# A bf16 scratch copy of the attention output, and the head of the next tile ahead of the retention step

**Trace summary.** How to read it: one execution, slowest core, us unless ns; L and a number is a source line. 1 busy time by engine, 2 the same in 40 slices (tenths; PEclk the granted TensorE clock), 3 DMA queues, 4 the chain that set the end, 5 groups by cost and what they waited for, 6 DMA issues and landing times. The chain is left out here.

```text
span 10039.5 us, 77052 instructions; the slowest of 8 cores (9902.7 to 10039.5 us)
## 1 busy us (share of the span) xinstructions
PE 4136.3 (41%) x21732; PEld 2118.0 (21%) x21732; DVE 4204.2 (42%) x6912; ACT 1185.6 (12%) x2333; POOL 2674.5 (27%) x1398
## 2 busy tenths in 40 slices
PE   4315555555446656662111111111111056666665
PEld 4213333333322222220000000010000022222222
DVE  0014444444312222224777767767777622222222
ACT  0002222222211111110000000000000000000000
POOL 0002222212200000003665655666656600000000
PEclk9756666666678878885555555555555576666667
DMA  5450000000031211122000000000000022222222
GB/s 133 81 140 18 26 26 26 26 26 26 9 66 60 72 62 49 49 64 47 9 9 17 9 9 9 9 16 10 9 9 9 26 108 84 85 89 91 92 93 79
DMA packets 153935, 470.12 MB, mean 47 GB/s; under 512 B 36953, under 2 KB 86233, under 8 KB 130993
## 3 DMA queue, kind: packets, MB, share of 16 engines
q0 software_dynamic: 62752, 237.45, 8.7%
q1 hardware_dynamic: 85970, 218.30, 6.1%
q10 hardware_dynamic: 4800, 9.44, 0.3%
HBM read 408.73 MB, written 107.22 MB: 51 GB/s over the span
## 5 line engine op out<-in xcount | busy, mean ns | idle before, releaser
L2025 PE MATMUL pb<-he_bf,we_sb 128*128 128x512 bf16 x4096 | 1042.3, 426 | 41.5 <-DVE he_bf L2010 41.5
L1777 POOL TENSOR_TENSOR av3g<-av3g,prod3g 128x1024 f32<-128x1024 f32 x256 | 694.9, 2714 | 37.3 <-POOL prod3g L1770 0.9
L1402 PE MATMUL pb<-xt,winp_sb 128*128 128x512 bf16 x2816 | 623.1, 385 | 106.8 <-DVE xt L1393 103.4
L1770 POOL TENSOR_TENSOR prod3g<-attw,kvtm 128x1024 bf16<-128x1024 bf16 x256 | 646.2, 2524 | 37.3 <-POOL av3g L1762 0.4
L1730 POOL TENSOR_TENSOR prod3g<-qtm,kvtm 128x1024 bf16<-128x1024 bf16 x128 | 347.9, 2718 | 873.2 <-DVE att L1735 831.7
L2025 PEld LDWEIGHTS pb<-he_bf,we_sb 128*128 128x128 bf16 x4096 | 436.7, 107 | 646.5 <-issue 523.0
L1770 DVE TENSOR_TENSOR prod<-attw,kvtm 128x1024 bf16<-128x1024 bf16 x192 | 560.3, 2918 | 20.1
L1777 DVE TENSOR_TENSOR av<-av,prod 128x1024 f32<-128x1024 f32 x192 | 530.3, 2762 | 21.1 <-DVE prod L1770 1.4
L2010 DVE TENSOR_TENSOR he_bf<-min_bf,gb 128x512 bf16<-128x512 bf16 x512 | 217.7, 425 | 726.8 <-PE pb L2025 578.4
L2017 POOL DMA_DIRECT2D we_sb<-webf_s x56 | 29.7, 530 | 1806.1 <-PE pb L2025 1806.1
L1422 POOL DMA_DIRECT2D woutb<-woutbf_s x64 | 33.9, 529 | 1695.5 <-PE pb L1435 1459.1
(11 more groups left out here) (430 smaller groups left out, 7869.5 us busy)
## 6 DMA issues: line engine op xcount, KB each, us to landing
we_sb<-webf_s POOLq DMA_DIRECT2D x64, 2048.0 KB, 8.1
woutb<-woutbf_s POOLq DMA_DIRECT2D x64, 704.0 KB, 5.1
stage<-fWe POOLq DMA_DIRECT2D x8, 2048.0 KB, 14.7
webf_s<-stage SPq DMA_DIRECT2D x8, 2048.0 KB, 7.3
xfm_s<-x_fm SPq DMA_DIRECT2D x16, 1024.0 KB, 3.9
xb_s<-xb1t SPq DMA_DIRECT2D x16, 1024.0 KB, 4.7
xb<-xb_s SPq DMA_DIRECT2D x16, 1024.0 KB
xfc<-xfm_s SPq DMA_DIRECT2D x128, 128.0 KB
```

The lines of the kernel that those rows point to most:

```text
L1402: mmg([(lambda e, j=j, ug=ug, kc=kc, bank=bank: e.matmul(bank[:, 0:TT2], winv[:, kc, 256 * j + 128 * ug:256 * j + 128 * (ug + 1)], xt2v[:, ...
L1770: eng(lambda e, g=g, kvb=kvb, pr=pr: e.tensor_tensor(out=pr[:].rearrange("p (h d) -> p h d", d=HD), in0=attw[:].rearrange("p (h g) -> p h ...
L1777: eng(lambda e, pr=pr, acc=acc: e.tensor_add(out=acc[:], in0=acc[:], in1=pr[:]), rd=(pk, ak), wr=(ak,))
L2025: hev=hev: e.matmul(pb[oc][:, 0:512], wevv[:, kc, 128 * oc:128 * (oc + 1)], hev[:, kc, :], start=(x == 0 and kc == 0), stop=(x == 7 and kc ...
```

**Starting point.**

| | before |
|---|---|
| time, median of 2 runs | 9987.71 us (9954.51 to 10020.9) |
| the profiled execution, its own time | 10041.08 us |
| its span, slowest core (core 1) | 10039.5 us |
| spans of all cores | 9902.7 to 10039.5 us |
| PE busy | 4136.3 us (41%) |
| DVE (VectorE) busy | 4204.2 us (42%) |
| POOL (GpSimd) busy | 2674.5 us (27%) |
| ACT (ScalarE) busy | 1185.6 us (12%) |
| loads of x in stage 1, first and last issue | 664.5 and 2468.0 us |
| loads of xb1 in stage 2, first and last issue | 2902.7 and 4366.5 us |
| last x1c of stage 2 | 4563.3 us |

**Computes.**

```python
h = _layernorm(x) * (1 + ca) + sa
x = x + ga * attn(h)
# inside attn (input x is h):
xn = _ln(x, norm1_w, norm1_b)
q, k, v = xn @ wq + bq, xn @ wk + bk, xn @ wv + bv      # 16 heads of 64
ret = ((q k^T) * hd ** -0.5 * Dmat) v                    # causal decay, per head
gn = groupnorm(ret) * gn_w + gn_b
h = silu(xn @ wg + bg) * gn @ wo + bo
x = x + h                                                # "xb1" in the kernel
x2 = _ln(x, norm2_w, norm2_b)
u, g = split(x2 @ w_in + b_in)                           # 2730 wide, padded to 2816
x = x + (silu(u) * g @ w_out + b_out)
```

**Change tried.** Three things change. In stage 1 head1 becomes an ordinary function and runs whole before tailD of the tile before. Stage 1 also stores a second, bf16 copy of xb1, through GpSimd's queue, which converts. Stage 2 loads that copy into xb_bf, drops the cast and the f32 buffer of 4096 columns, uses bf16 for the statistics and the normalisation, and loads the f32 values of xb1 for the residual in pieces, one output block at a time, into two small buffers.

```diff
-        def head1_gen(t):
+        def head1(t):
...
-        def tailD(t, gA=None):
+        def tailD(t):
             for b in range(2):
                 for jp in range(4):
                     retp(b, jp)
-                    if gA is not None:
-                        for _ in range(5):
-                            next(gA, None)
...
             op("sync", lambda e, t=t: e.dma_start(out=xb1_s[t], in_=xb1t[:]),
                waits=c.dep_waits(("xb1",), ()), incs=[(sds, 16)])
             c.register(("xb1",), (), sds)
+            op("gpsimd", lambda e, t=t: e.dma_start(out=xb1b_s[t], in_=xb1t[:]),
+               waits=c.dep_waits(("xb1",), ()), incs=[(S["dgb1"], 16)])
+            c.register(("xb1",), (), S["dgb1"])
...
         for t in range(NT1):
-            gA = head1_gen(t + 1) if t + 1 < NT1 else None
+            if t + 1 < NT1:
+                head1(t + 1)
             if t > 0:
-                tailD(t - 1, gA)
-            if gA is not None:
-                for _ in gA:
-                    pass
+                tailD(t - 1)
...
-    xb12 = sb("xb12", [128, NCH * TT2], F32, p2s)
+    xbc0 = sb("xbc0", [128, TT2], F32, p2s)
+    xbc1 = sb("xbc1", [128, TT2], F32, p2s)
...
                 op("sync", lambda e, t=t, f=f: e.dma_start(
-                    out=xb4v[:, f], in_=xb1_s[2 * t + f].rearrange(
+                    out=xb4v[:, f], in_=xb1b_s[2 * t + f].rearrange(
                         "p (c t) -> p c t", t=TT)),
-                    waits=c.dep_waits((), ("xb1",)), incs=[(sdh, 16)])
-                c.register((), ("xb1",), sdh)
-            A_(lambda e: e.activation(out=xbsq[:], in_=xb12[:], func=AF.Square),
-               rd=("xb1",), wr=("s_",))
-            V(lambda e: e.tensor_copy(out=xb_bf[:], in_=xb12[:]), rd=("xb1",), wr=("xbbf",))
+                    waits=c.dep_waits((), ("xbbf",)), incs=[(sdh, 16)])
+                c.register((), ("xbbf",), sdh)
+            A_(lambda e: e.activation(out=xbsq[:], in_=xb_bf[:], func=AF.Square),
+               rd=("xbbf",), wr=("s_",))
...
                         in_=xfm_s[2 * t + f][:, TT * oc:TT * (oc + 1)]),
                         waits=c.dep_waits((), (xfk,)), incs=[(sdh, 16)])
                     c.register((), (xfk,), sdh)
+                    op("sync", lambda e, t=t, f=f, oc=oc, xbc=xbc: e.dma_start(
+                        out=xbc[:, TT * f:TT * (f + 1)],
+                        in_=xb1_s[2 * t + f][:, TT * oc:TT * (oc + 1)]),
+                        waits=c.dep_waits((), (xbk,)), incs=[(sdh, 16)])
+                    c.register((), (xbk,), sdh)
...
-                    scalar=fm("b_out")[:, oc:oc + 1], in1=xbv[:, oc, :],
-                    op0=ALU.add, op1=ALU.add), rd=(slot, "xb1"), wr=("hm2",))
+                    scalar=fm("b_out")[:, oc:oc + 1], in1=xbc[:],
+                    op0=ALU.add, op1=ALU.add), rd=(slot, xbk), wr=("hm2",))
```

More of the change, by code:

```diff
@@ L242, in build @@
     xb1_s = dsc("xb1_s", [NT, 128, NCH * TT])
+    xb1b_s = dsc("xb1b_s", [NT, 128, NCH * TT], BF16)
     x1_s = dsc("x1_s", [NT, 128, NCH * TT])
@@ L260, in build @@
     S["dgb2"] = ctx.sem("dgb2")
+    S["dgb1"] = ctx.sem("dgb1")
     big = contextlib.ExitStack()
@@ L720, in head1_gen @@
                     waits=c.dep_waits((), (xk,)), incs=[(sdh, 16)])
-                yield
                 c.register((), (xk,), sdh)
@@ L1189, in p1 @@
         NT1 = NTILES or NT
-        for _ in head1_gen(0):
-            pass
+        head1(0)
         for _ in headB_gen(0):
@@ L1217, in p1 @@
         op("sync", lambda e: e.nop(), waits=[w(sds), (S["dsA1"], S["dsA1"].c)])
+        op("gpsimd", lambda e: e.nop(), waits=[(S["dgb1"], S["dgb1"].c)])
         op("vector", lambda e: e.nop(), waits=[w(sv)])
@@ L1266, in p2 @@
         rowt2 = x1c0
-        xbv = xb12[:].rearrange("p (c t) -> p c t", t=TT2)
+        xbv = xb_bf[:].rearrange("p (c t) -> p c t", t=TT2)
         xt2v = xt2[:].rearrange("p (c t) -> p c t", t=TT2)
         sv3 = s_bf[:].rearrange("p (c t) -> p c t", t=TT2)
-        xb4v = xb12[:].rearrange("p (c f t) -> p f c t", f=2, t=TT)
+        xb4v = xb_bf[:].rearrange("p (c f t) -> p f c t", f=2, t=TT)
         V = lambda emit, rd=(), wr=(), ww=(): op("vector", emit, waits=list(ww),
@@ L1391, in p2 @@
                 V(lambda e, kc=kc: e.tensor_sub(out=hm2[:], in0=xbv[:, kc, :],
-                  in1=pb[3][:, 0:TT2]), rd=("xb1", "s6"), wr=("hm2",))
+                  in1=pb[3][:, 0:TT2]), rd=("xbbf", "s6"), wr=("hm2",))
                 V(lambda e, kc=kc: e.scalar_tensor_tensor(
@@ L1421, in p2 @@
                 xfk = "xf0" if oc % 2 == 0 else "xf1"
+                xbc = xbc0 if oc % 2 == 0 else xbc1
+                xbk = "xbc0" if oc % 2 == 0 else "xbc1"
                 op("gpsimd", lambda e, oc=oc, wb_=wb_: e.dma_start(
@@ L1438, in p2 @@
                     rd=("s_", wk_), wr=(slot,))
-                V(lambda e, oc=oc, bank=bank: e.scalar_tensor_tensor(
+                V(lambda e, oc=oc, bank=bank, xbc=xbc: e.scalar_tensor_tensor(
                     out=hm2[:], in0=bank[:, 0:TT2],
-                    scalar=fm("b_out")[:, oc:oc + 1], in1=xbv[:, oc, :],
-                    op0=ALU.add, op1=ALU.add), rd=(slot, "xb1"), wr=("hm2",))
+                    scalar=fm("b_out")[:, oc:oc + 1], in1=xbc[:],
+                    op0=ALU.add, op1=ALU.add), rd=(slot, xbk), wr=("hm2",))
                 x1c = x1c0 if oc % 2 == 0 else x1c1
```

**After the run.** Run time went up by 3.8%.

The changed kernel takes 10442.23 us (median of 11 runs, 10302.84 to 10489.26) against 10021.06 us (median of 10) for the kernel before. The ratio is 1.038, 95% interval 1.0312 to 1.0448: slower by 3.8%. The forecast was 10430 us.

The account below looks back on a forecast made before the run. The prediction took stage 2 to be bound by SyncE's serial chain of awaited transfers in the loop over eight output blocks. Its terms: 9988 + 375 - 30 + 100 = about 10430 us, range 10310 to 10530.

Parts of the forecast that it names:

- The main cause: Stage 2 output-block loop: two added loads lengthen SyncE's serial chain and hm waits for them, 6.7 us x 56 = 375 us.
- The tile's start: Stage 2, start of each tile: halved load saves 3 to 4 us, removed cast nothing; about 30 us in eight tiles.
- The head of the next tile ahead of the retention step: Stage 1: head1 put ahead of tailD exposes about 9 us, 7 net in 14 tiles, 100 us added.
- The added bf16 store "costs little": Stage 1: the extra bf16 store goes out on an idle queue and costs little; no figure given.
- The rival: Stages 1 and 2: added loads overlap, head1 hides, only the halved load counts; about 9960 us (within 2%: 5%).

**Why the prediction was right.**

The changed kernel took 10442 us where 10430 was forecast, 3.8% more than before (interval 3.1 to 4.5%). The mechanism was right; that the two figures lie 12 us apart is partly luck. The forecast added 442 us to the kernel before, while 3.8% is about 380 us, and the stages together grew by 404 us in the profiled executions.

**The main cause.** In the loop over output blocks of stage 2 SyncE issues each load only when the load before has landed, all on one semaphore, and the loop is bound by that chain and not by its matmuls (6.53 us of a turn of 15.17). The change put two more loads of 128 KB into every turn, and the first vector operation of a block behind the last of them. A turn grew from 10.62 to 16.41 us, 56 times 5.79 = 324 us of the roughly 400 by which the two changed stages grew. Two runs show it. With the two loads left out a turn took 10.77 us and the whole was 0.5% above before (interval 0.0 to 1.0%), with the growth of stage 1 still in it. With the loads kept and only their waiting for one another undone, by semaphores of their own, a turn took 12.27 us: 4.14 of the 5.79 us went with the waits, at equal bytes. Of the 1.65 that stayed 0.99 is hm, which still stands behind the loads.

**Its size was a little too high.** The forecast was 6.7 us per turn and 375 us in all, by 5.8 for the loads and 0.9 for hm. All loads of a turn measured 6.54 us before and 11.83 after, so the two cost 5.29; hm cost 0.93; and the second store followed the first 0.45 us sooner (2.33 in place of 2.78). The two stores are 3.1 to 3.8 us apart in the mean when a load of the next weights is in flight between them and 2.0 to 2.1 when none is, and that was so in 331 of the 448 turns before and in 64 after. The forecast took no account of it. The price of the loads was read from one tile of one core, where from the first issue to x1c are 5.89 us in the mean; the 5.5 us that it gives for one turn are 5.68 in the rows that it names. The whole term was 51 us too high.

**The tile's start.** Forecast: the halved load saves 3 to 4 us, the removed cast nothing, 30 us in all. With the two added loads left out the time between block loops was 131.4 us in place of 134.8, which is 28 us in eight tiles, and in the changed kernel the statistics still waited for Square, the operation on ScalarE that they need, at 3.62 us. Right.

**The head of the next tile ahead of the retention step.** Head1 loads and transposes the next tile and makes its sums. Forecast: run whole and ahead it exposes 9 us, 7 net, 14 times, 100 us. Done alone in the kernel before it cost 95.8 us in stage 1 and 1.0% of the whole (0.5 to 1.5%). VectorE starts the retention step 8.0 us later, the step itself is 1.7 us shorter without the steps between (33.5 us against 35.2), and a tile takes 6.6 us more, 93 us in 14 tiles (core 5, means of 13). Right, in mechanism and in size.

**The added bf16 store "costs little".** Nearly so: it cost 15.4 us in stage 1 beside the interleaved head and 2 to 5 beside the one run ahead. It is the term that was put at nothing without a row to show it.

**The rival.** It had the added loads overlap, and head1 hide while VectorE finishes h_fm, the normalised tile. Neither happens: the loads are issued 2.6 to 3.4 us apart, and head1 goes past its first two transposes only when the last vector operation that reads the single x_fm buffer and the PSUM bank of the next transposes has ended, 1.0 us before VectorE is through with h_fm (one tile of core 7). The prediction gave no such reason; the trace does. What the rival says of the loads does hold once they stop waiting for each other, though not in full: from the issue of the last load of a pair to hm are then 3.69 us, where one alone took 2.62.

The Trainium skill, "DMA: Bandwidth & Descriptors", section "Anatomy of one DMA", gives each transfer a fixed part of about 2.0 us beside its bytes over 436 GB/s, fitted on transfers that GpSimd issues. Worked out by that page, as an estimate, a load of 128 KB takes 2.3 us and one of 256 KB 2.6. The trace has 2.62 to 3.41 us and 3.90 us on SyncE's queue. A line through the two that ended at hm, 2.62 and 3.90, has 1.3 us fixed and 1.3 for each 128 KB, as an estimate from two points: size costs more here than the page's line gives, and the measurement decides. The same page's "Rules for kernel authors" says, for overlapping a transfer with compute, to issue it early and wait on its semaphore late. No run here tests that: with separate semaphores the loads overlap one another, worth 4.14 us a turn, but still go out behind the stores of the block before.

**What to carry to other kernels.**

Before splitting a resident f32 buffer into pieces that are loaded again, see what ends the last wait of that loop: if it is a chain of transfers issued one after another on one semaphore, a piece costs its whole latency, here 2.6 to 3.4 us for 128 KB, and not its bytes. Count the awaited transfers in a turn, times the turns. Independent small loads want semaphores of their own, and work that fits into another step's gaps (here 1.7 us for a head that costs 8.0 when it stands alone) should stay there. What no run tried is to issue the loads ahead of the stores of the block before, for which there are two buffers of each already: of the 16.41 us of a turn 3.6 pass between x1c and the first load.

**What was not expected of the hardware.**

- A load of 256 KB took 1.3 us longer than one of 128 KB (3.90 and 2.62 us from issue to the waiting operation), so merging two small loads gave 1.93 us a turn and not the whole latency of one.
- One VectorE TENSOR_SCALAR of 128x256 f32 took 0.76 us beside a GpSimd TENSOR_TENSOR, in each of 14 tiles (0.76 to 0.81), and 0.35 us otherwise. The Trainium skill, "GPSIMD Engine Reference", section "Specifications", says that GpSimd shares its SBUF interfaces with VectorE, with contention for some kinds of vector instruction; the 0.76 us agrees with it, which kind this one is no run here shows.
- The converting store on GpSimd's queue landed 8.5 us after its issue (median of 16, kernel after), the plain f32 store of the same tile on SyncE's queue after 4.7. How much of that is the conversion and how much the queue no run here shows.
- The matmuls of the block loop took 457 ns each in place of 408, at a mean granted clock of 0.71 in the block loops in place of 0.80 (cores 7 and 1), where PE sat idle for 382.6 us in place of 139.4. It cost nothing here, since the transfers set the pace.
